# Gated attention with a top-k low-rank layer on 8 cores: second tile's energies by halves of the array, and where the low parts of b, one division and two skip products are done

## The chip, the cores and the metric

One Trainium2 chip, all 8 cores, each with its own batches; nothing passes between cores. The metric is the device time in microseconds of the slowest core. TensorE multiplies, VectorE, ScalarE and GpSimd do the rest, and each takes its instructions in the order written; semaphores order the engines among themselves.

## The reference, cut to what matters

```
x = x + tanh(g_xattn) * xattn(layernorm(x), ctx)
x = x + tanh(g_ffn)   * ffn(layernorm(x))

xattn:  q = Wq u;  k = Wk c;  v = Wv c                  # per batch, 64 channels
        attention = softmax(q^T k / sqrt(64))           # 512 x 128
        return Wskip u + attention applied to v
ffn:    scores = xf Wr^T;  top 16 of 64, softmax -> G   # 0 for the others
        h = einsum('nd,krd->nkr', xf, A)                # 64 x 16 hidden
        return 2 * einsum('nkr,kdr->nd', h * G, B)
```

x is (32, 64, 512), the context (32, 64, 128), all float32.

## The kernel before, in words

A core has four batches. Two batches of 64 channels are stacked to a tile of 128 partitions; there are two tiles (t = 0 and 1), each 128 x 512, cut into four chunks of 128 columns (q = 0 to 3). The whole program is straight-line code with an order written out by hand for every engine; nothing plans it.

**Attention.** Wq and Wk are first multiplied together, and the result with the context gives g (ps_g). ScalarE copies g into a block-diagonal matrix g_bd of 256 columns, one head (b = 0 and 1, one batch each) per diagonal block, which VectorE has cleared. `energies` (L670) multiplies a chunk of the normalised tile with g_bd: 128 tokens by two heads of 128. `largest` (VectorE) takes the negated maximum of each head, `exps` (ScalarE, L339) the exponentials with their sums, `reciprocals` (VectorE) the inverse of the sums, `divide` (GpSimd, L275; the last one VectorE, L465) the normalised probabilities. `turn_prob` (L694) transposes them on TensorE into PSUM, `copy_pt` (VectorE and ScalarE) copies them out, `attend` (L711) multiplies them with v, one 64-row half of the output for each head, on top of what `skip` (L685) has put there. `add_x_*` and `center` make the second layer norm's input xf, and `turn_xf` transposes it. `keep_busy` (L814) issues small products on constants that nothing reads.

**The second layer.** Every float32 factor of a large product is split into a high part, a copy rounded to fp32r by ScalarE, and a low part, the difference, by VectorE or GpSimd; products are high by high, high by low and low by high. `hidden` (L766) does this for a (four groups g, halves n of 128 rows, parts 0 to 2 for the three products); part 0 of group 0 goes chunk by chunk, as the turned xf comes in. `score`, `turn_scores`, `find_top`, `make_gates` and `turn_gates` make the gates between hidden groups. `multiply` (VectorE) scales the hidden values by gates in PSUM, `high_hg` (ScalarE) and `low_hg` (VectorE) split them, `project_first` (L796) and `project_last` (L808) multiply with b, and `finish` adds x and stores.

**Low parts of b.** Of the eight chunks j of b, VectorE makes 0 to 3 in two instructions of 1024 columns and chunk 7 in one of 512 (`low_b`, L582, from b_raw and b_hi, both in SBUF); GpSimd makes 4 to 6 (L286). ScalarE's `split_b` makes b_hi two chunks at a time.

Of the kernel before, what the change touches and what calls it, by code (L numbers as in the profile page):

```python
# [6 lines left out]
F32 = mybir.dt.float32  # L7
# [6 lines left out]
P = 128  # L14
# [6 lines left out]
def build_program(batches, C, N, M, K, RANK):  # L21
# [56 lines left out]
    table_warm = sb("table_warm", [P, 1])  # L78
    qk_product = sb("qk_product", [P, C])
# [8 lines left out]
    g_bd = sb("g_bd", [P, TILES, 2, M])  # L88
# [44 lines left out]
    pt_parts = [[(0, 1), (2, 3)], [(0, 1), (2,), (3,)]]  # L133
# [22 lines left out]
    ps_out = [[bank[5][:, 0:N // 2], bank[5][:, N // 2:N]], [bank[7][:, 0:N // 2], bank[1][:, 0:N // 2]]]  # L156
    gate_exp = [bank[5][:, 0:K], bank[6][:, 0:K]]
# [59 lines left out]
    last_norm_made = sem("last_norm_made")  # L217
    norm_made = sems("norm_made")
# [8 lines left out]
    gates_made = sems("gates_made")  # L227
    hg_made = sem("hg_made")
# [3 lines left out]
    with stack, nc.Block() as block:  # L232
# [24 lines left out]
        def _(pool):  # L257
# [17 lines left out]
            def divide(t, q):  # L275
                pool.wait_ge(rec_made[t], q + 1)
                nc.gpsimd.tensor_tensor(prob_n[t][:, q], prob[t][:, q], prob_rec[t][:, q].unsqueeze(2).to_broadcast([P, 2, M]),  # L277
                                        ALU.mult).then_inc(norm_made[t], 1)
# [20 lines left out]
            divide(0, 1)  # L299
            divide(0, 2)  # L300
            divide(0, 3)
            for q in range(CHUNKS - 1):
                divide(1, q)
# [14 lines left out]
        def _(act):  # L318
# [20 lines left out]
            def exps(t, q):  # L339

                act.wait_ge(max_made[t], q + 1)
                for b in range(2):
                    w = nc.scalar.activation(prob[t][:, q, b, :], ps_e[t][q][:, b * M:(b + 1) * M], ACT.Exp,  # L343
                                             bias=minus_max[t][:, q, b:b + 1], accum_out=ps_e[t][q][:, 2 * M + b:2 * M + b + 1])
                w.then_inc(exp_made[t], 1)

            def copy_pt(t, part):
                first, last = pt_parts[t][part][0], pt_parts[t][part][-1]
                act.wait_ge(pt_made[t], part + 1)
                nc.scalar.activation(prob_t[t][:, first:last + 1].rearrange("p q b n -> p (q b n)"),  # L350
                                     ps_pt[t][part][:, 0:(last - first + 1) * 2 * P], ACT.Copy).then_inc(pt_copied_act[t], 1)
# [37 lines left out]
            for t in range(TILES):  # L389
                act.wait_ge(g_made[t], 1)  # L390
                for b in range(2):
                    own = slice(b * C, (b + 1) * C)
                    w = nc.scalar.activation(g_bd[own, t, b, :], ps_g[t][own, 0:M], ACT.Copy)
                w.then_inc(g_copied[t], 1)
            exps(0, 0)
            act.wait_ge(vs_in, 16)
            nc.scalar.activation(tanh_g[:], g_both, ACT.Tanh).then_inc(tanh_made, 1)
            act.wait_ge(tanh_made, 1)
            nc.scalar.activation(skip_w[:], ws_bd, ACT.Copy, scale=tanh_g[:, 0:1]).then_inc(skip_w_made, 1)
# [3 lines left out]
            act.wait_ge(v_made, 1)  # L403
            nc.scalar.activation(v[:].rearrange("p t c -> p (t c)"), ps_v[:, 0:TILES * P], ACT.Copy,
                                 scale=tanh_g[:, 0:1]).then_inc(v_copied, 1)
            for q in range(CHUNKS):
                exps(1, q)
# [526 lines left out]
```

## Time and profile before

| | |
|---|---|
| time, median of 3 runs | 51.82 us (50.67 to 51.90) |
| profiled execution | 50.73 us, span of the slowest core 49.1 us |
| spans of the 8 cores | 48.1 to 49.1 us, granted clock 0.999 to 1.000 |
| busy: TensorE products | 43.7 us, 89% |
| busy: weight loads | 37.3 us, 76% |
| busy: VectorE, ScalarE, GpSimd | 29.8, 25.4, 21.6 us |
| DMA | 5.79 MB, mean 118 GB/s; the stores of the result land 2.1 us after issue (median) |

All times are microseconds from the span's start on the slowest core, unless another core is named. Busy time of products includes tails that overlap the next one, so the distance between starts says more than the duration. A float32 product shows as two instructions. "Idle before" is the time in which an engine did nothing just ahead of an instruction, with what ended it; "issue" means that the profile shows nothing that it waited for.

### The profile page before, as it was taken

What the parts mean: (1) busy time and instruction counts of PE and PEld (TensorE: products, weight loads), DVE (VectorE), ACT (ScalarE), POOL (GpSimd) and SP (SyncE); (2) the same over time, 40 slices, a digit from 0 to 9 for tenths busy, and PEclk for the clock granted to TensorE, in tenths of its full rate; (3) what the DMA queues carried; (4) which work ended last, traced back from release to release, by engine and by line L of the source; (5) the groups of instructions that cost most, each with busy time, mean ns of one, the idle gap of its engine ahead of it and who ended that gap; (6) DMA issues with size and microseconds to landing.
All of it is one profiled execution on the core that took longest, in us unless ns stands there. A gap on an engine that the chain in (4) does not pass through costs nothing.

```text
span 49.1 us, 1166 instructions; the slowest of 8 cores (48.1 to 49.1 us)
## 1 busy us (share of the span) xinstructions
PE 43.7 (89%) x331; PEld 37.3 (76%) x331; DVE 29.8 (61%) x90; ACT 25.4 (52%) x73; POOL 21.6 (44%) x31
## 2 busy tenths in 40 slices
PE   1998966999999999999999999999999999999400
PEld 1995755888766556779999999999667889999300
DVE  0300625997877695995879999899998205030120
ACT  0092360699799968799999994794030000000000
POOL 2300040041997693090789999999940000000000
PEclk9999999999999999999999999999999999999999
DMA  0189698899999999500000000000000000333002
GB/s 0 13 235 239 140 148 168 321 395 364 310 297 337 354 357 317 230 20 0 0 0 0 13 0 0 7 0 0 0 0 0 0 0 13 111 103 107 0 22 92
DMA packets 3031, 5.79 MB, mean 118 GB/s; under 512 B 336, under 2 KB 1872, under 8 KB 3024
## 3 DMA queue, kind: packets, MB, share of 16 engines
q1 hardware_dynamic: 2592, 5.31, 36.4%
q10 hardware_dynamic: 432, 0.39, 2.5%
q8 instruction: 3, 0.05, 0.3%
q14 instruction: 4, 0.03, 0.3%
HBM read 5.18 MB, written 0.52 MB: 116 GB/s over the span
## 4 chain that ended last, share of the span: by engine, by line
PE 78%; DMA 8%; issue 3%; DVE 2%; POOL 1%; ACTq 1%; DVEq 0%; POOLq 0%
PE bank L780 9%; DMA x_sb<-x 8%; PE bank L659 8%; PE bank L792 8%; PE bank L785 8%; PE bank L661 8%; PE bank L660 8%; PE bank L682 8%; PE bank L723 5%; PE bank L692 4%; PE bank L708 4%; PE bank L732 3%; PE bank L817 2%; PE bank L750 2%; POOL rstd L267 1%
## 5 line engine op out<-in xcount | busy, mean ns | idle before, releaser
L659 PE MATMUL bank<-b_hi,hgt_hi 128*128 128x256 f32 (+1 forms) x24 | 7.7, 322 | 0.1
L661 PE MATMUL bank<-b_hi,hgt_lo 128*128 128x256 f32 (+1 forms) x24 | 7.7, 319 | 0.0
L660 PE MATMUL bank<-b_lo,hgt_hi 128*128 128x256 f32 (+1 forms) x24 | 7.7, 319 | 0.0
L817 PE MATMUL bank<-const-bfloat16-1.0 128*128 128x128 bf16 x67 | 6.3, 258 | 1.1 <-PEq L32 1.1
L817 PEld LDWEIGHTS bank<-const-bfloat16-1.0 128*128 128x128 bf16 x67 | 5.4, 118 | 1.5 <-issue 1.2
L343 ACT ACTIVATE prob<-bank,minus_max 128x128 f32<-128x128 f32 x16 | 5.2, 404 | 2.4 <-DVE minus_max L462 2.4
L284 POOL TENSOR_TENSOR a_lo<-a_raw,a_hi 128x512 fp32r<-128x512 f32 x4 | 6.0, 1538 | 0.0
L590 DVE TENSOR_TENSOR result<-bank,signed_x 128x256 f32<-128x256 f32 x4 | 1.6, 422 | 7.0 <-PE bank L661 7.0
L659 PEld LDWEIGHTS bank<-b_hi,hgt_hi 128*128 128x128 f32 x24 | 4.5, 188 | 0.8 <-issue 0.5
L661 PEld LDWEIGHTS bank<-b_hi,hgt_lo 128*128 128x128 f32 x24 | 4.5, 188 | 0.4
L288 POOL TENSOR_TENSOR b_lo<-b_raw,b_hi 128x512 fp32r<-128x512 f32 x3 | 4.8, 1614 | 0.0
L660 PEld LDWEIGHTS bank<-b_lo,hgt_hi 128*128 128x128 f32 x24 | 4.5, 188 | 0.3
L780 PE MATMUL bank<-xft_hi,a_hi 128*128 128x256 f32 x32 | 4.7, 286 | 0.0
L277 POOL TENSOR_TENSOR prob_n<-prob,prob_rec 128x256 f32<-128x256 f32 x7 | 4.1, 612 | 1.4 <-DVE prob_rec L474 1.4
L267 POOL TENSOR_TENSOR rstd<-mean_var,minus_half 128x1 f32<-128x1 f32 x2 | 1.1, 550 | 8.1 <-DVE mean_var L454 8.1
L682 PE MATMUL bank<-g_bd,xn 128*128 128x256 f32 x16 | 3.9, 387 | 0.8 <-DVE xn L458 0.8
L792 PE MATMUL bank<-xft_hi,a_lo 128*128 128x256 f32 x32 | 4.5, 284 | 0.0
L785 PE MATMUL bank<-xft_lo,a_hi 128*128 128x256 f32 x32 | 4.5, 284 | 0.0
L780 PEld LDWEIGHTS bank<-xft_hi,a_hi 128*128 128x128 f32 x32 | 4.1, 188 | 0.3 <-issue 0.2
L585 DVE TENSOR_TENSOR b_lo<-b_raw,b_hi 128x1024 fp32r<-128x1024 f32 (+1 forms) x3 | 4.2, 1408 | 0.0
L383 ACT ACTIVATE hgt_hi<-bank 128x512 fp32r<-128x512 f32 x4 | 2.4, 598 | 3.5 <-DVE bank L568 3.5
L785 PEld LDWEIGHTS bank<-xft_lo,a_hi 128*128 128x128 f32 x32 | 4.1, 189 | 0.0
(93 smaller groups left out, 84.1 us busy)
## 6 DMA issues: line engine op xcount, KB each, us to landing
b_raw<-b SPq DMA_DIRECT2D x4, 512.0 KB, 12.9
a_raw<-a SPq DMA_DIRECT2D x3, 512.0 KB, 9.1
a_raw<-a SPq DMA_DIRECT2D x2, 256.0 KB, 7.2
out<-result SPq DMA_DIRECT2D x4, 128.0 KB, 2.1
x_sb<-x ACTq DMA_DIRECT2D x3, 128.0 KB, 4.1
vs_sb<-vs SPq DMA_DIRECT2D x1, 129.0 KB, 5.8
qkc_sb<-qkc SPq DMA_DIRECT2D x1, 128.0 KB, 3.3
x_sb<-x SPq DMA_DIRECT2D x1, 128.0 KB, 5.0
```

The costliest lines, as they stand in the source:

```text
L284: nc.gpsimd.tensor_tensor(a_lo[:, g, chunks], a_raw[:, g, chunks], a_hi[:, g, chunks].bitcast(F32), ALU.subtract).then_inc(a_lo_made, 1)
L288: nc.gpsimd.tensor_tensor(b_lo[:, j], b_raw[:, j], b_hi[:, j].bitcast(F32), ALU.subtract).then_inc(b_lo_made, 1)
L343: w = nc.scalar.activation(prob[t][:, q, b, :], ps_e[t][q][:, b * M:(b + 1) * M], ACT.Exp, bias=minus_max[t][:, q, b:b + 1], accum_out=ps_ ...
L585: nc.vector.tensor_tensor(b_lo[:, own], b_raw[:, own], b_hi[:, own].bitcast(F32), ALU.subtract).then_inc(dve_b_lo_made, 1)
L659: nc.tensor.matmul(dst, hi_l, hi_r, start=start, stop=False)
L660: nc.tensor.matmul(dst, hi_l, lo_r, start=False, stop=False)
L661: return nc.tensor.matmul(dst, lo_l, hi_r, start=False, stop=stop)
L682: nc.tensor.matmul(ps_e[t][q][:, 0:2 * M], xn[t][:, q * P:(q + 1) * P], g_bd[:, t].rearrange("p b m -> p (b m)"), start=True, stop=True).t ...
L780: nc.tensor.matmul(dst, a_hi[:, g, c, own], xft_hi[:, c], start=n == 0 and c == 0, stop=False)
L785: nc.tensor.matmul(dst, a_hi[:, g, c, own], xft_lo[:, c], start=False, stop=False)
L792: w = nc.tensor.matmul(dst, a_lo[:, g, c, own], xft_hi[:, c], start=False, stop=n == 1 and c == CHUNKS - 1)
L817: nc.tensor.matmul(unused[:, 0:P], ones, ones, start=True, stop=True)
```

## The change

* Tile 1's energies: instead of one product of 128 rows and 256 columns per chunk, `energies_last` issues two of 64 rows and 128 columns, one for each head, into different banks. A unit u of tile 1 is now one head of two chunks, not two heads of one. g of tile 1 is copied in one piece to g_last. The last `turn_prob` and `attend` go by head.
* Banks: ps_pt's second part lies in bank 3, the first half of ps_y of tile 1 in bank 6.
* Order on TensorE: skip(1,1) ahead of the first turn_prob, skip(1,0) behind it.
* The division of tile 0, chunk 1, is two scaled copies by ScalarE, between its copy of v and the exponentials of tile 1.
* VectorE copies one constant column into copied_zero right after its first memset.
* Two hidden products of part 2 (low a, chunk 0) stand after chunk 1 of part 0.
* ScalarE copies b_raw's chunks 0 to 3 to PSUM (`copy_b`), and VectorE subtracts b_hi from there, chunk by chunk (`low_b_first`); ScalarE's split_b(2) stands behind high_hg(1).

```diff
-    g_bd = sb("g_bd", [P, TILES, 2, M])
+    g_bd = sb("g_bd", [P, 2, M])
+    g_last = sb("g_last", [P, M])
-    ps_pt = [[bank[5], bank[6]], [bank[5], bank[6], bank[0]]]
+    ps_pt = [[bank[5], bank[3]], [bank[5], bank[3], bank[0]]]
-    ps_y = [[ps_y_first[:, 0:N // 2], ps_y_first[:, N // 2:N]], [bank[3][:, 0:N // 2], bank[1][:, 0:N // 2 + 1]]]
+    ps_y = [[ps_y_first[:, 0:N // 2], ps_y_first[:, N // 2:N]], [bank[6][:, 0:N // 2], bank[1][:, 0:N // 2 + 1]]]
+    def unit(ap, t, u):
+        return ap[:, u] if t == 0 else ap[:, slice(u // 2 * HALVES, (u // 2 + 1) * HALVES), u % 2]
+    ps_b = [bank[1], bank[6]]
...
@@ GpSimd
             divide(0, 0)
-            divide(0, 1)
             divide(0, 2)
             divide(0, 3)
...
@@ ScalarE
+            def divide_by_act():
+                act.wait_ge(rec_made[0], 2)
+                for i in range(2):
+                    w = nc.scalar.activation(prob_n[0][:, 1, i], prob[0][:, 1, i], ACT.Copy, scale=prob_rec[0][:, 1, i:i + 1])
+                w.then_inc(act_norm_made, 1)
+            def copy_pt_last(b):
+                act.wait_ge(pt_made[1], 2 + b)
+                nc.scalar.activation(prob_t[1][:, HALVES:CHUNKS, b], ps_pt[1][1 + b][:, 0:HALVES * P].rearrange("p (q n) -> p q n", n=P),
+                                     ACT.Copy).then_inc(pt_copied_act[1], 1)
+            def copy_b(j):
+                if j == 0:
+                    act.wait_ge(scores_copied, 1)
+                elif j == 1:
+                    act.wait_ge(gates_made[1], 1)
+                else:
+                    act.wait_ge(dve_b_lo_made, j - 1)
+                nc.scalar.activation(ps_b[j % 2][:], b_raw[:, j], ACT.Copy).then_inc(b_copied, 1)
...
+            copy_v()
+            divide_by_act()
+            exps(1, 0)
...
             split_b(0)
+            copy_b(0)
             split_b(1)
-            split_b(2)
+            copy_b(1)
             copy_gates()
+            copy_b(2)
             high_hg(0)
             high_hg(1)
+            split_b(2)
+            copy_b(3)
+            high_hg(2)
             split_b(3)
-            high_hg(2)
             high_hg(3)
...
@@ VectorE
             nc.vector.memset(g_bd[:], 0.0).then_inc(zeroed, 1)
+            nc.vector.tensor_copy(copied_zero[:], nc.const_aps.tensor(0.0, (P, 1), F32))
...
+            def low_b_first(j):
+                dve.wait_ge(b_copied, j + 1)
+                nc.vector.tensor_tensor(b_lo[:, j], ps_b[j % 2][:], b_hi[:, j].bitcast(F32), ALU.subtract).then_inc(dve_b_lo_made, 1)
...
             largest(1, 2)
+            largest(1, 3)
             reciprocals(1, 0)
-            largest(1, 3)
             copy_pt(0, 0, 0)
...
-            low_b(0)
+            low_b_first(0)
             multiply(0)
             multiply(1)
+            low_b_first(1)
             low_hg(0)
             multiply(2)
-            low_b(1)
+            low_b_first(2)
             low_hg(1)
+            low_b_first(3)
             multiply(3)
             low_hg(2)
             low_hg(3)
-            low_b(3, 1)
+            low_b_last()
...
@@ TensorE
+            def energies_last(q):
+                if q == 0:
+                    pe.wait_ge(g_copied[1], 1)
+                if q < 2:
+                    pe.wait_ge(xn_made[1], q + 1)
+                if q == 2:
+                    pe.wait_ge(rec_made[0], 3)
+                for b in range(2):
+                    own = slice(b * C, (b + 1) * C)
+                    w = nc.tensor.matmul(ps_e[1][q // HALVES * 2 + b][:, q % HALVES * M:(q % HALVES + 1) * M],
+                                         xn[1][own, q * P:(q + 1) * P], g_last[own], start=True, stop=True)
+                if q % 2 == 1:
+                    w.then_inc(e_made[1], 1)
...
                 if (t, s) == (1, 0):
-                    pe.wait_ge(rec_made[1], 1)
+                    pe.wait_ge(rec_made[0], 4)
...
+                pe.wait_ge(norm_made[t], 2 * part + 1 + t)
+                if (t, part) == (0, 0):
+                    pe.wait_ge(act_norm_made, 1)
+                if t == 0 and part == 0:
+                    pe.wait_ge(v_copied, 1)
+                elif t == 0:
+                    pe.wait_ge(rec_made[1], 1)
...
+            def turn_prob_last(b):
+                if b == 0:
+                    pe.wait_ge(norm_made[1], 3)
+                    pe.wait_ge(pt_copied_act[0], 1)
+                else:
+                    pe.wait_ge(last_norm_made, 1)
+                for n in range(HALVES):
+                    w = nc.tensor.transpose(ps_pt[1][1 + b][:, n * P:(n + 1) * P], prob_n[1][:, HALVES + n, b, :], ident[:])
+                w.then_inc(pt_made[1], 1)
...
+            energies_last(3)
+            skip(1, 1)
             turn_prob(0, 0)
             skip(1, 0)
             turn_prob(0, 1)
-            skip(1, 1)
             attend(0, 0)
             turn_prob(1, 0)
             attend(0, 1)
-            turn_prob(1, 1)
-            turn_prob(1, 2)
+            turn_prob_last(0)
+            turn_prob_last(1)
             attend(1, 0)
-            attend(1, 1)
-            attend(1, 2)
+            attend(1, 1, [0])
+            attend(1, 1, [1])
             turn_xf(0, 0)
             turn_xf(0, 1)
-            keep_busy(7, bank[6])
+            keep_busy(7, bank[3])
...
-                        for c in range(CHUNKS):
+                        for p, c in ((0, 0), (0, 1), (2, 0), (0, 2), (0, 3)):
                             for n in range(2):
-                                hidden(g, n, part, [c])
+                                hidden(0, n, p, [c])
+                    elif (g, part) == (0, 2):
+                        for n in range(2):
+                            hidden(0, n, 2, range(1, CHUNKS))
```

## Rows read from the trace of the kernel before

**Rows 1.** stretches (us): busy us by engine (instructions), granted clock, DMA share, GB/s.
```profile
0.00:7.77 7.77, 5.62 (x63) 4.92 (x63) 2.10 (x7) 2.80 (x7) 1.29 (x9) 1.00 0.65 130
...
21.18:22.40 1.22, 1.22 (x9) 1.09 (x9) 0.97 (x4) 1.12 (x3) 0.98 (x1) 1.00 0.02 7
...
22.40:34.20 11.80, 11.80 (x102) 11.80 (x101) 10.71 (x34) 10.19 (x17) 10.48 (x11) 1.00 0.01 2
```

**Rows 2.** chain that ended last (start us, us, what), from 11.88 us.
```profile
11.88 1.78 PE bank L682 x8
...
14.87 0.44 PE bank L708 x4
...
15.75 0.58 PE bank L723 x4
...
18.09 1.12 PE bank L723 x12
...
19.97 0.41 PE bank L817 x7
...
21.22 1.34 PE bank L780 x8
...
23.52 0.95 PE bank L785 x8
...
35.81 0.08 issue
...
38.92 0.23 PE bank L659
```

**Rows 3.** timeline of TensorE, 64-row products (start us, us, what).
```profile
5.62 0.39 PE L832 MATMUL bank<-ctx_sb,qk_product 64*64 64x128 f32 x4
```

**Rows 4.** timeline of ScalarE, around its edits.
```profile
10.00 0.40 ACT L399 ACTIVATE skip_w<-vs_sb,tanh_g 128x128 f32<-128x128 f32 x1
...
13.04 0.37 ACT L343 ACTIVATE prob<-bank,minus_max 128x128 f32<-128x128 f32 x1 [0.36 <-DVE minus_max L462]
...
17.96 0.66 ACT L350 ACTIVATE prob_t<-bank 128x256 f32<-128x256 f32 x2 [0.41 <-PE bank L708]
...
18.51 0.91 ACT L357 ACTIVATE xf<-signed_x,minus_x_sum 128x256 f32<-128x256 f32 x2
...
20.75 0.95 ACT L362 ACTIVATE xft_hi<-bank 128x128 fp32r<-128x128 f32 x3 [0.30 <-PE bank L732]
...
27.67 2.00 ACT L337 ACTIVATE b_hi<-b_raw 128x1024 fp32r<-128x1024 f32 x2
...
29.75 0.38 ACT L379 ACTIVATE gates_t<-bank 128x256 f32<-128x256 f32 x1
...
31.04 1.20 ACT L383 ACTIVATE hgt_hi<-bank 128x512 fp32r<-128x512 f32 x2 [0.90 <-DVE bank L568]
```

**Rows 5.** timeline of VectorE; the first row is core 3's first COPY.
```profile
14.31 0.42 DVE L480 COPY prob_t<-bank 128x256 f32<-128x256 f32 x1 [0.36 <-issue]
...
12.52 1.25 DVE L462 TENSOR_REDUCE minus_max<-bank 128x2 f32<-128x256 f32 x3
...
14.65 0.42 DVE L480 COPY prob_t<-bank 128x256 f32<-128x256 f32 x1 [0.24 <-issue]
...
16.08 0.68 DVE L469 TENSOR_TENSOR prob_n<-prob,prob_rec 128x256 f32<-128x256 f32 x1
...
17.02 0.69 DVE L480 COPY prob_t<-bank 128x512 f32<-128x512 f32 x1 [0.27 <-PE bank L708]
...
17.63 0.68 DVE L486 SCALAR_TENSOR_TENSOR signed_x<-bank,x_sb 128x512 f32<-128x512 f32 x1
...
31.73 0.69 DVE L574 TENSOR_TENSOR hgt_lo<-bank,hgt_hi 128x512 fp32r<-128x512 f32 x1 [0.20 <-ACT hgt_hi L383]
```

**Rows 6.** low b by line: ns min/median/max, first and last start, forms.
```profile
L585 DVE TENSOR_TENSOR b_lo<-b_raw,b_hi x3: 683/1448/2092, 28.9 to 37.6; 128x1024 fp32r<-128x1024 f32 x2, 128x512 fp32r<-128x512 f32 x1
...
L288 POOL TENSOR_TENSOR b_lo<-b_raw,b_hi x3: 1286/1290/2267, 31.4 to 33.9; 128x512 fp32r<-128x512 f32 x3
```

More of the change, by code:

```diff
@@ L217, in build_program @@
     last_norm_made = sem("last_norm_made")
+    act_norm_made = sem("act_norm_made")
     norm_made = sems("norm_made")
@@ L227, in build_program @@
     gates_made = sems("gates_made")
+    b_copied = sem("b_copied")
     hg_made = sem("hg_made")
@@ L298, in _ @@
             divide(0, 0)
-            divide(0, 1)
             divide(0, 2)
             divide(0, 3)
-            for q in range(CHUNKS - 1):
-                divide(1, q)
+            divide(1, 0)
+            divide(1, 1)
+            divide(1, 2)
             low_a0(0)
@@ L337, in split_b, with exps @@
                 nc.scalar.activation(b_hi[:, own], b_raw[:, own], ACT.Copy).then_inc(b_hi_made, 1)
[L339 to L344, printed above, removed]
-                w.then_inc(exp_made[t], 1)
[L347 to L351, printed above, removed]
+            def exps(t, u):
+                act.wait_ge(max_made[t], u + 1)
+                for i in range(2):
+                    w = nc.scalar.activation(unit(prob[t], t, u)[:, i], ps_e[t][u][:, i * M:(i + 1) * M], ACT.Exp,
+                                             bias=unit(minus_max[t], t, u)[:, i:i + 1], accum_out=ps_e[t][u][:, 2 * M + i:2 * M + i + 1])
+                w.then_inc(exp_made[t], 1)
@@ L388, in _ @@
             act.wait_ge(zeroed, 1)
[L389 to L394, printed above, removed]
+            act.wait_ge(g_made[0], 1)
+            for b in range(2):
+                own = slice(b * C, (b + 1) * C)
+                w = nc.scalar.activation(g_bd[own, b, :], ps_g[0][own, 0:M], ACT.Copy)
+            w.then_inc(g_copied[0], 1)
+            act.wait_ge(g_made[1], 1)
+            nc.scalar.activation(g_last[:], ps_g[1][:, 0:M], ACT.Copy).then_inc(g_copied[1], 1)
             exps(0, 0)
[L396 to L399, printed above, removed]
+            make_skip_w()
             exps(0, 1)
@@ L402, in _ @@
             exps(0, 3)
[L403 to L407, printed above, removed]
-            copy_pt(0, 1)
+            copy_v()
+            divide_by_act()
+            exps(1, 0)
+            exps(1, 1)
+            exps(1, 2)
+            exps(1, 3)
+            copy_pt_first()
             high_a0(0)
             high_a0(1)
-            act.wait_ge(wr_in, 16)
-            nc.scalar.activation(wr_hl[:, :, 0], wr_raw[:], ACT.Copy).then_inc(wr_hi_made, 1)
-            copy_pt(1, 1)
-            copy_pt(1, 2)
+            high_wr()
+            copy_pt_last(0)
+            copy_pt_last(1)
             center(0, 0)
@@ L835, in _ @@
             for q in range(CHUNKS):
-                energies(0, q)
+                energies_first(q)
+            pe.wait_ge(constants_made, 4)
             value(0)
@@ L842, in _ @@
             keep_busy(4, bank[3])
-            for q in range(CHUNKS):
-                energies(1, q)
-            pe.wait_ge(constants_made, 4)
+            energies_last(0)
+            energies_last(1)
+            energies_last(2)
+            energies_last(3)
+            skip(1, 1)
             turn_prob(0, 0)
```

110 lines of the change are left out of this document (58 added, 52 removed).

## The prediction

> **What bounds the kernel now.** I read the chain that ended last first, then stretches, then each engine's timeline where the edits lie. From 22.40 us to the last product TensorE works without a pause: 11.80 of 11.80 us busy, full clock (2.4 GHz level) [rows 1]. Eight products of 256 columns take 0.95 us there [rows 2], and the only later pause is 0.08 us at 35.81 us [rows 2]. So the end moves by what moves the first hidden product (21.22 us in the chain), by the pauses between its eight products, and by that 0.08 us. Those eight take 1.34 us where the same number takes 0.95 us [rows 2]; in their stretch weight loads fill 1.09 of 1.22 us while products look busy only because their tails overlap [rows 1]. They wait for ScalarE's copies of the turned second tile, begun at 20.75 us and 0.95 us long [rows 4]. About 0.27 us of the extra 0.39 us lies between the second and the third chunk, the rest is the last product's tail.
>
> Ahead of that three engines pass work to each other: TensorE from 11.88 us (energies 1.78 us, then turning and attending in groups such as 0.58 us) [rows 2], ScalarE (exponentials from 13.04 us, transposed-probability copies at 17.96, centring at 18.51) [rows 4], VectorE (maxima at 12.52, copies from 14.65, last division at 16.08, copy at 17.02, sum at 17.63) [rows 5].
>
> **The change, part by part.**
>
> *Energies of tile 1 as pairs over 64 partitions.* Removed: 8 instructions, 1.78 us [rows 2]. Added: 16 of half the columns on half the rows. The nearest row is a pair of 64-row products of 128 columns: its four instructions span 0.39 us with the last one's tail, of which one alone is 0.27 us (0.39 us holds 0.12 us of later starts), so a pair occupies about 0.12 + 0.11 = 0.23 us [rows 3]; I take 0.25, four pairs 1.00 us. A change between whole and partial tiles of the array costs 0.15 us: attending is 0.43 us of work (two heads side by side, each two instructions of 256 columns; eight of whole height take 1.78 us, so 0.22 or less for each) in 0.58 us, and four transposes between products of their own kind take 0.44 us [rows 2]. Twice 0.15 gives 1.30 us, 0.5 us less than now. Bounds: no overlap, 1.78 + 0.30 = 2.08 us (0.3 worse); perfect overlap without drain, 0.85 us (0.9 better). The Trainium skill (TensorE: Matmul & The Clock Gate, Part 3, The mechanism) has tiles on separate row groups run side by side, a few ns apart; by that a pair is 0.21 us, the stage 1.15 us, and the end is the same, as TensorE is not what decides next.
>
> The first maximum now needs two pairs: 11.72 (11.88 less a tail of 0.16) + 0.15 + 0.5 + tail 0.16, about 12.6 us against 12.52 now. Then four maxima at 0.42 us (three are 1.25 [rows 5]) run to 14.3 us, the reciprocal of the first unit, then the copy of turned probabilities.
>
> *Other skip order.* skip(1,1) before the first turn, skip(1,0) after it, other banks: the same two products. What vanishes is the wait of skip(1,0) for the first reciprocal of tile 1, about 0.3 us; the second turn takes over that wait, and at 14.5 us it is met. With the pairs, TensorE has turned the second part at about 14.95 us instead of 15.31.
>
> *One divide by ScalarE.* GpSimd loses one of seven divisions. ScalarE gains two scaled copies of 128 columns: the nearest row is 0.40 us with a pointer scale (skip_w) [rows 4], overlapping to 0.3 us each, so 0.6 us between the copy of v and the exponentials. There are 0.36 us of idle there now, ahead of 13.04 [rows 4], so all exponentials of tile 1, and what stands behind them on ScalarE (pt copy, a0, wr, pt copies, centring), start 0.2 us later. Bounds 0 and 0.4 us. Its waiter, the first turn, wants it at 13.6 us and has it at 13.3. GpSimd, one division lighter, is never later than now, so nobody waits longer for it.
>
> *One-column copy at the start.* VectorE's first COPY starts 0.24 us after anything it could wait for ("issue"), on another core 0.36 us [rows 5]. If it is a first-use cost, it moves to where VectorE waits for x. Worth 0.24 us on VectorE at 14.65, zero if it isn't. The smaller memset and the three instead of four g copies on ScalarE lie ahead of the wait for the normalised x: nothing.
>
> *Sum up to the hidden products.* VectorE: the copies at 14.4 and 14.85, the second done at 15.25, where now the first only starts at 14.65 [rows 5]. attend(0,0) starts at 15.3 instead of 15.75, turn_prob(1,0) ends 16.5 (16.92 now). The last division starts 16.25 (+0.17), its successor, the copy at 17.02, at 16.85 as that copy waited 0.34 us for TensorE, and the sum follows 0.6 us behind: 17.45 instead of 17.63. ScalarE, 0.2 us late, has spent its idle 0.41 us ahead of 17.96 [rows 4] and does the last copies at 17.7 and 18.0, centring at 18.3 instead of 18.51. The last attend is now one head behind the other, 256 columns each; it can't start before the second copy, about 18.4 us, and ends near 18.9 instead of 19.21. Turning tile 0 ends 19.77, the seven filler products (0.41 us [rows 2]) keep their length and end at 20.17 instead of 20.37, ScalarE's copies start 20.55. So 0.20 us of the 0.5 arrive. Bounds 0 (fillers and centring stay) and 0.35 us (VectorE's end).
>
> *Moved pair.* Two products of low a, chunk 0, go into the 0.27 us pause; 2 x 0.119 = 0.24 us leave the later group. Their operand stands in GpSimd's queue right behind the last division; nothing waits. Bounds 0 and 0.27 us; 0.24 taken.
>
> *PSUM copies.* VectorE's low parts of b now: 1.45 and 2.09 us for 1024 columns, 0.68 for 512 [rows 6]; GpSimd's own of 512 columns are 1.29 us but 2.27 us when VectorE's falls into one [rows 6]. After: four of 512 columns with one operand in PSUM, like the low part of hg, 0.69 us (0.60 apart) with GpSimd busy [rows 5]. The Trainium skill (SBUF — State Buffer, Who interferes with whom) says that a VectorE instruction with one SBUF input doesn't contend with GpSimd; the trace agrees at 0.69 us. ScalarE pays four copies of 512 columns: 0.60 us (PSUM source, nearest) to 1.0 us (1024 columns, two in 2.00, surely above) [rows 4]; 0.60 taken. Two stand ahead of the copy of the turned gates: it comes at 29.7 us, as now (29.75 [rows 4]), since ScalarE was free from 29.67 (second and third split, 27.67 + 2.00 [rows 4]) and all before it is 0.2 us earlier and 1.0 us shorter (the third split moves behind). From there VectorE needs two multiplications, low b, low hg, multiplication, low b, low hg, each 0.60: low hg(1) is ready at 34.4, and its product, now at 35.89 after the pause, wants it at 35.4. So the 0.08 us goes. The third split ends at 33.1 instead of 29.67; GpSimd's three low b then run 33.1 to 36.9, the last wanted at 38.2 (its product stands at 38.92 with a tail of 0.16 [rows 2], less 0.52): 1.3 us to spare. No DMA or queue is touched.
>
> **Sum.** 0.20 + 0.24 + 0.08 = 0.52 us off the profiled execution: 50.73 - 0.52 = 50.2 us (span 48.6). The three runs shown reach from 50.67 to 51.90, their median 51.82 is 1.09 above the profiled execution; a median placed like it would be 51.3. I forecast the sum.
>
> **Rivals.**
> 1. The early gain is absorbed: pairs without overlap (0.3 us longer) or ScalarE later than 0.35 us. For: the fillers and ScalarE's row are rigid. Against: ScalarE's 0.41 us idle at 17.55. It leaves 0.32 us at most, or 0.2: 50.4 to 50.55.
> 2. Everything TensorE saves arrives (0.5 pairs, 0.3 wait, less the fillers' slack): hidden products 0.7 us earlier, 50.73 - 1.02 = 49.7. Against: VectorE's and ScalarE's chains.
> 3. Costly PSUM copies: at 1.0 us each, the gates copy is 0.9 us late, low hg(2) 0.3 us late for product 4: 50.5. Slower than before only above 1.3 us a copy.
> 4. Slower: the clock falls. TensorE, faster now, pauses about 0.35 us ahead of attend(0,0) and again near 18.2 us, and has used half of its rows before. Eight products would take 1.9 instead of 0.95 us at the 1.2 GHz level; a stretch of 1.05 us costs the 0.52 us gained, 2 us give 51.2. Against: the clock stayed at 1.00 through 2.15 us without products in the first 7.77 [rows 1].
> 5. The moved pair doesn't fit (the pause shrank): 50.45.
>
> **Numbers.** Forecast 0.50; rival 1 0.16; rival 2 0.12; rival 3 0.06; rival 4 0.07; rival 5 0.09. Own range of the likeliest 49.95 to 50.5. Range 49.7 to 51.4: rival 2 at the low end, rival 4 and a median like the one before at the high end. Two per cent (1.0 us) is about what a measurement of this kernel can tell from no change: faster by more 0.10 (49.7 is 2.0% under 50.73, so most of rival 2), slower 0.05 (the longer stretches of rival 4), within it the other 0.85. Only the very low end of the range is outside two per cent.
>
> **What would show it.** Energies of tile 1 in 1.2 to 1.35 us; first exponential of tile 1 at 13.2 to 13.3; no issue gap at the first pt copy; hidden products starting 0.2 us earlier (against the first energies) and no pause between chunks; low b of VectorE at 0.69 us, none of GpSimd's at 2.27; no pause at the third product of b. Wrong if ScalarE's copies to PSUM exceed 1 us, the pairs take over 1.8 us, or the clock shows under 1.

## The result, and the profile after

The changed kernel takes 49.25 us (median of 6 runs, 49.14 to 49.63). The kernel before took 51.86 us beside it (6 runs, 50.67 to 52.05). The ratio is 0.971 with a 95% interval of 0.964 to 0.978. Ratios are taken from executions in which no core or die fell behind the others, and where an experiment below has too few of them it has no ratio, and only the distances inside its profile are compared. The two profiled executions, 50.73 and 49.14 us, differ by 1.59 us, where 0.52 us was forecast.

To see where 1.59 us went I cut the span by starts of instructions, so that neither the arrival of x nor a product's tail enters. E is the first product of the energies, H the first hidden product, B the first product of b (512 columns), Q the first of 256 columns in `project_last`. Each entry is the median over the 8 cores of one profiled execution.

| distance, us | before | after | gain | forecast |
|---|---|---|---|---|
| E to H (attention) | 13.41 | 13.38 | 0.03 | 0.20 |
| H to B (hidden) | 13.01 | 12.68 | 0.33 | 0.24 |
| B to Q (24 products of 512 columns) | 5.98 | 5.60 | 0.38 | 0.08 |
| Q to the last product (47 steps) | 5.56 | 5.33 | 0.23 | 0 |
| last product to VectorE's last addition | 0.75 | 0.38 | 0.37 | 0 |

The gains add up to 1.34 us, as on the two slowest cores themselves (38.71 to 37.37 us from E to the last addition). The other 0.25 us lie outside: x arrived 0.05 earlier, the end behind the last addition is 0.10 shorter (2.62 to 2.52), and the time around the span 0.09 (1.63 to 1.54). No edit is known to touch these three.

First the stretches of the slowest core, core 1 (columns as in [rows 1]).

```profile
21.10:22.30 1.20, 1.20 (x11) 1.20 (x11) 0.97 (x4) 1.11 (x3) 0.99 (x1) 1.00 0.03 10
22.30:33.93 11.63, 11.63 (x101) 11.62 (x100) 10.21 (x36) 11.13 (x21) 7.58 (x9) 1.00 0.01 1
```

The first row answers to the 1.22 us of [rows 1]: weight loads now fill it (1.20 of 1.20, where 1.09 of 1.22 were filled), with 11 products instead of 9. The granted clock stays at 1.00, the 2.4 GHz level, in every stretch of the span. In 22.30 to 33.93 ScalarE does 11.13 us of work (10.19 in 11.80 before), VectorE 10.21 (10.71) and GpSimd 7.58 (10.48). ScalarE has four copies more. GpSimd has no less to do: its low parts of b begin 1.6 us later, so a part of them falls behind this stretch, and two of its subtractions no longer take 2.27 us instead of 1.29 (below).

Next the chain that ended last, of the changed kernel (start us, us, what).

```profile
11.81 1.12 PE bank L748 x16
12.92 0.05 DVE minus_max L512
...
21.15 0.66 PE bank L854 x4
21.80 0.23 PE bank L868 x2
22.03 0.45 PE bank L854 x4
...
33.93 0.23 PE bank L714
34.16 0.23 PE bank L715
...
44.87 0.13 PE bank L716
...
45.04 0.04 issue
45.09 0.42 DVE result L643
```

Three things are to be seen. The energies of tile 1 (L748) take 1.12 us where [rows 2] has 1.78, but right behind them the chain leaves TensorE for VectorE. The moved pair (L868 x2) stands between two groups of L854 with no pause. And between the last product and the last addition (L643) there is almost nothing, while the chain of the kernel before has a gap there, and another one in its products of b:

```profile
35.57 0.23 PE bank L661
35.81 0.08 issue
35.89 0.47 PE bank L659
...
46.07 0.41 issue
46.48 0.42 DVE result L590
```

The forecast used the row of 0.08 us and passed over the two rows that turned out larger: the 0.47 us of a product whose neighbours have 0.23, and 0.41 us of "issue" at the very end. TensorE's timeline of the same kernel gives the starts (start us, us, what).

```profile
35.41 0.40 PE L661 MATMUL bank<-b_hi,hgt_lo 128*128 128x512 f32 x1
35.89 0.47 PE L659 MATMUL bank<-b_hi,hgt_hi 128*128 128x512 f32 x1
36.20 0.40 PE L660 MATMUL bank<-b_lo,hgt_hi 128*128 128x512 f32 x1
```

From 35.41 to 36.20 are 0.79 us where two steps of 0.233 make 0.47. The pause is 0.32 us on this core, not 0.08 (over the 8 cores B to Q has 0.38 more than in the changed kernel): the chain puts its pieces end to end and counts the full latency of a product that started late as work.

The attention stage of the changed kernel, ScalarE's timeline ([rows 4] of the kernel before):

```profile
12.39 0.79 ACT L376 ACTIVATE prob_n<-prob,prob_rec 128x128 f32<-128x128 f32 x2
13.09 0.37 ACT L350 ACTIVATE prob<-bank,minus_max 128x128 f32<-128x128 f32 x1
...
17.71 0.66 ACT L387 ACTIVATE prob_t<-bank 128x256 f32<-128x256 f32 x2
18.25 0.91 ACT L394 ACTIVATE xf<-signed_x,minus_x_sum 128x256 f32<-128x256 f32 x2
...
27.50 0.58 ACT L409 ACTIVATE bank<-b_raw 128x512 f32<-128x512 f32 x1
```

and VectorE's ([rows 5]):

```profile
12.57 1.42 DVE L512 TENSOR_REDUCE minus_max<-bank 128x2 f32<-128x256 f32 x4
14.45 0.42 DVE L530 COPY prob_t<-bank 128x256 f32<-128x256 f32 x1 [0.34 <-PE bank L774]
...
19.30 0.43 DVE L548 SCALAR_TENSOR_TENSOR signed_x<-bank,x_sb 128x257 f32<-128x257 f32 x1 [0.34 <-PE bank L797]
19.84 0.74 DVE L555 TENSOR_SCALAR xf<-signed_x,minus_x_sum 128x128 f32<-128x128 f32 x3
...
39.64 0.90 DVE L643 TENSOR_TENSOR result<-bank,signed_x 128x256 f32<-128x256 f32 x2 [2.12 <-PE bank L716]
```

VectorE's timeline of the kernel before has, for the sum of tile 1's second half (19.30 above) and for the first two additions of the result (39.64 above):

```profile
19.38 0.43 DVE L498 SCALAR_TENSOR_TENSOR signed_x<-bank,x_sb 128x257 f32<-128x257 f32 x1 [0.16 <-DVE signed_x L494]
...
40.43 0.76 DVE L590 TENSOR_TENSOR result<-bank,signed_x 128x256 f32<-128x256 f32 x2 [2.11 <-PE bank L661]
```

TensorE's timeline of the changed kernel where the last attend ends:

```profile
17.17 0.66 PE L784 MATMUL bank<-ident,prob_n 128*128 128x128 f32 x4
17.76 1.37 PE L797 MATMUL bank<-prob_t,v 128*64 128x256 f32 x8
19.06 0.66 PE L806 MATMUL bank<-ident,xf 128*128 128x128 f32 x4
...
20.28 0.87 PE L806 MATMUL bank<-ident,xf 128*128 128x128 f32 x4 [0.16 <-DVE xf L555]
21.09 0.71 PE L854 MATMUL bank<-xft_hi,a_hi 128*128 128x256 f32 x4
```

and the one row of the kernel before that answers to 19.06:

```profile
19.16 0.80 PE L732 MATMUL bank<-ident,xf 128*128 128x128 f32 x4
```

The first hidden product starts at 21.09 us. Before it was 21.18 [rows 1], with x 0.05 us later: 0.03 to 0.04 us are left of everything that the front edits saved.

Last, the low parts of b in the changed kernel (ns min/median/max, as in [rows 6]):

```profile
L634 DVE TENSOR_TENSOR b_lo<-bank,b_hi x4: 678/679/681, 28.7 to 34.1; 128x512 fp32r<-128x512 f32 x4
L295 POOL TENSOR_TENSOR b_lo<-b_raw,b_hi x3: 1294/1297/1302, 33.0 to 35.5; 128x512 fp32r<-128x512 f32 x3
```

No instruction of 2.09 us on VectorE or of 2.27 on GpSimd [rows 6] is left.

### The profile page after: what moved, and what is told of

The parts are those of the page before. It is cut to its first block, busy times and chain, and to the rows that moved or that the text cites. A ratio compares the mean times of both kernels' runs of the same rounds, so it can differ in the third digit from the quotient of the medians.

```text
span 47.6 us, 1190 instructions; the slowest of 8 cores (47.0 to 47.6 us)
## 1 busy us (share of the span) xinstructions
PE 42.9 (90%) x335; PEld 37.1 (78%) x335; DVE 28.3 (60%) x93; ACT 27.3 (57%) x78; POOL 19.1 (40%) x30
## 4 chain that ended last, share of the span: by engine, by line
PE 77%; DMA 7%; DVE 5%; issue 3%; DVEq 0%
PE bank L854 8%; PE bank L868 8%; PE bank L859 8%; PE bank L716 8%; PE bank L715 8%; PE bank L714 8%; DMA qkc_sb<-qkc 7%; PE bank L797 5%; PE bank L893 5%; PE bank L734 4%; PE bank L748 2%; PE bank L760 2%; PE bank L908 2%; PE bank L824 2%; PE bank L806 2%
## 5 line engine op out<-in xcount | busy, mean ns | idle before, releaser
L643 DVE TENSOR_TENSOR result<-bank,signed_x 128x256 f32<-128x256 f32 x4 | 1.7, 425 | 6.3 <-PE bank L716 6.2
L291 POOL TENSOR_TENSOR a_lo<-a_raw,a_hi 128x512 fp32r<-128x512 f32 x4 | 5.0, 1290 | 0.0
L295 POOL TENSOR_TENSOR b_lo<-b_raw,b_hi 128x512 fp32r<-128x512 f32 x3 | 3.8, 1298 | 2.7 <-ACT b_hi L344 2.7
L868 PE MATMUL bank<-xft_hi,a_lo 128*128 128x256 f32 x32 | 4.7, 283 | 0.0
L854 PE MATMUL bank<-xft_hi,a_hi 128*128 128x256 f32 x32 | 4.6, 283 | 0.0
L284 POOL TENSOR_TENSOR prob_n<-prob,prob_rec 128x256 f32<-128x256 f32 x6 | 3.5, 612 | 1.8 <-DVE prob_rec L524 1.8
L854 PEld LDWEIGHTS bank<-xft_hi,a_hi 128*128 128x128 f32 x32 | 4.1, 189 | 0.2 <-issue 0.2
L344 ACT ACTIVATE b_hi<-b_raw 128x1024 fp32r<-128x1024 f32 x4 | 4.2, 1050 | 0.0
L868 PEld LDWEIGHTS bank<-xft_hi,a_lo 128*128 128x128 f32 x32 | 4.1, 189 | 0.0
L512 DVE TENSOR_REDUCE minus_max<-bank 128x2 f32<-128x256 f32 x8 | 3.0, 412 | 1.0 <-PE bank L734 0.9
```

Of the source, the lines that this page charges most:

```text
L284: nc.gpsimd.tensor_tensor(unit(prob_n[t], t, u), unit(prob[t], t, u), unit(prob_rec[t], t, u).unsqueeze(2).to_broadcast([P, 2, M]), ALU.mu ...
L291: nc.gpsimd.tensor_tensor(a_lo[:, g, chunks], a_raw[:, g, chunks], a_hi[:, g, chunks].bitcast(F32), ALU.subtract).then_inc(a_lo_made, 1)
L295: nc.gpsimd.tensor_tensor(b_lo[:, j], b_raw[:, j], b_hi[:, j].bitcast(F32), ALU.subtract).then_inc(b_lo_made, 1)
L344: nc.scalar.activation(b_hi[:, own], b_raw[:, own], ACT.Copy).then_inc(b_hi_made, 1)
L854: nc.tensor.matmul(dst, a_hi[:, g, c, own], xft_hi[:, c], start=n == 0 and c == 0, stop=False)
L868: w = nc.tensor.matmul(dst, a_lo[:, g, c, own], xft_hi[:, c], start=False, stop=n == 1 and c == CHUNKS - 1)
```

## The experiments

The questions: what made the products of `project_last` start every 113.4 ns on average instead of 118.3 (Q to last) and shortened the hidden stage by 0.10 us more than the pair can; what took 0.37 us from the tail; why the attention edits brought nothing; and what each edit is worth by itself. before_pad, after_unshifted, after_no_copy and after_pair_back ran on one chip. before_copy, after_low_b_back, low_b_back_no_copy and front_before ran on another, where cores 0 to 3 were granted a clock of about 0.98, so only cores 4 to 7 are used. after_all_shifted, after_divide_back and after_wr_late ran on a third, where several cores were granted 0.94 to 0.99, and their B to Q isn't compared. All other distances are medians over 8 cores.

**before_pad: the kernel before, with one unused column.** The column takes 32 bytes of each partition, where `copied_zero` has them in the changed kernel, and the tensors declared behind it move by 32 bytes: xft and hgt do, a and b, declared ahead of it, don't.

```diff
+    pad = sb("pad", [P, 1])
     qk_product = sb("qk_product", [P, C])
```

> The kernel before with one more on-chip tensor of one column that nothing uses, which moves every tensor behind it by 32 bytes, as copied_zero does in the changed kernel. Theory A (the address of the tiles sets the distance between products of 256 columns): the distance in project_last falls from 119 to 114 ns, the last product's result reaches VectorE about 0.36 us sooner, and the time falls by 0.6 to 0.9 us (ratio 0.983 to 0.988). Rival B (the distance comes from the edits to instructions, not from addresses): 119 ns, ratio 1.00.

Measured: 113.4 to 113.6 ns a step on six cores (117.8 on two), Q to last 5.33 us: the gain of that stage without any other edit. H to B 12.90 instead of 13.01. But B to Q grew to 6.07, so that H to Q is 18.98 where it was 19.00: what the hidden stage gained, the pause in front of the third chunk of b took. The tail stayed at 0.75, so the part of the expectation that put it down to the places was wrong. One run gave 50.50 us, beside 50.43 to 50.73 of the kernel before; there is no ratio. The last rows of its chain on core 4:

```profile
45.19 0.13 PE bank L662
...
45.36 0.41 issue
45.78 0.42 DVE result L591
```

**after_unshifted: the changed kernel with `copied_zero` declared last,** so that nothing is moved.

```diff
-    copied_zero = sb("copied_zero", [P, 1])
     qk_product = sb("qk_product", [P, C])
...
+    copied_zero = sb("copied_zero", [P, 1])
```

> The changed kernel with copied_zero declared last, so that all other tensors keep the address they have before the change, modulo 64 bytes; the copy into it stays. Theory A: product distance back at 119 ns in project_last, 0.6 to 0.9 us slower than the changed kernel, ratio to before 0.983 to 0.988. Rival B: as the changed kernel, ratio 0.971, 114 ns.

Measured: 118.5 ns a step, Q to last 5.57 (+0.24), H to B 12.79 (+0.11), the rest as in the changed kernel. 49.50 to 49.73 us, ratio to before 0.981 (0.975 to 0.987). So about 0.34 us of the gain come from where the operands lie, half of what was expected, since the tail has another cause. Here it does reach the end, because the pause at b is gone.

**after_all_shifted: the changed kernel with one more unused column ahead of all tensors,** so that both operands move together, from place 32 to place 0 modulo 64 bytes.

```diff
+    pad = sb("pad", [P, 1])
     qkc = sb("qkc_sb", [P, 2 * C + M])
```

> The changed kernel with an unused column ahead of all tensors: both operands of every large product move by 32 bytes, so they lie at 0 modulo 64 where the changed kernel has 32, and in both kernels the two operands of a product agree modulo 64. Theory E (products of 256 columns are fast when both operands lie at the same place modulo 64 bytes): 113.4 ns per product in project_last as in the changed kernel. Theory R (the stationary operand has to lie at 32 modulo 64): 118.3 ns as before.

Measured: 113.4 ns (113.6 on two cores), H to B 12.68 to 12.78. The one run took 51.06 us (kernel before: 50.66 to 51.17): on the slowest core x came 1.3 us later than in the changed kernel, and E to H took 13.89. Counting the columns gives for the kernel before a_hi, a_lo, b_hi, b_lo at 32 and xft and hgt at 0 modulo 64 bytes; for the changed one all at 32; here all at 0. So it isn't a matter of one good place: the products are faster when both operands stand at the same one. Only shifts by 32 bytes were tried, so modulo 64 isn't told from a larger power of two: by the same count the operands of the fast kernels also lie 64 bytes apart modulo 128.

**after_no_copy: the changed kernel without the one-column copy,** its tensor kept.

```diff
-            nc.vector.tensor_copy(copied_zero[:], nc.const_aps.tensor(0.0, (P, 1), F32))
```

> The changed kernel without the one-column copy; its tensor stays declared. If a first COPY costs VectorE 0.24 us, the copy of the first turned probabilities starts about 0.24 us after its releaser's usual distance, attend(0,0) 0.1 to 0.24 us later, and the time is 0.05 to 0.2 us longer than the changed kernel's. Rival (the gap had another cause, the address shift or the order): no gap, same time. Theory A expects 114 ns in project_last here; if the instruction itself made the gain of the late stages, it is 119 ns.

Measured: E to H 13.53 (+0.15), all other distances as in the changed kernel within 0.04, tail 0.38. 49.34 and 49.52 us, ratio 0.978 (0.970 to 0.986). The copy at the start is worth 0.15 us in this front.

**before_copy: the kernel before with the one-column copy alone,** its tensor last, so that no operand moves.

```diff
+    copied_zero = sb("copied_zero", [P, 1])
...
             nc.vector.memset(g_bd[:], 0.0).then_inc(zeroed, 1)
+            nc.vector.tensor_copy(copied_zero[:], nc.const_aps.tensor(0.0, (P, 1), F32))
```

> The kernel before with the one-column copy alone; its tensor is declared last, so no address changes. Theory P (VectorE's instruction stream stalls once for about 0.4 us at a fixed place, its 180th instruction, and in the kernel before that is the last addition): every instruction moves back by one, the stall falls into a wait, the last product to last addition takes 0.38 instead of 0.75 us; 119 ns per product in project_last stay; time 0.3 to 0.4 us lower, ratio about 0.993. The first COPY's gap of 0.24 us goes, but nothing waits for it here, so the stretch from the first energies to the first hidden product stays at 13.40. Rival (the late tail comes from the PSUM copies or from the other order of ScalarE): tail 0.75 us, ratio 1.00.

Measured: E to H 13.41, no gain at all in the old front, though VectorE's first COPY starts 6.74 us after E instead of 6.88 and has no idle ahead of it; B to Q 5.92 to 6.06 and 118.2 ns as before; tail 0.38 instead of 0.75. One run of 50.61 us beside 50.48 to 51.21 of the kernel before, no ratio. The end of its chain on core 4:

```profile
45.11 0.13 PE bank L663
...
45.29 0.04 issue
45.33 0.42 DVE result L592
```

The gap of 0.41 us is 0.04 here, and the only difference is one instruction of VectorE 35 us earlier. So the gap hangs on the number of instructions ahead of the last addition. In program order, with the waits counted, it is VectorE's 180th instruction in the kernel before and in before_pad, the 181st here and the 185th in the changed kernel.

**after_pair_back: the moved pair back in its group.**

```diff
-                        for p, c in ((0, 0), (0, 1), (2, 0), (0, 2), (0, 3)):
+                        for p, c in ((0, 0), (0, 1), (0, 2), (0, 3)):
...
-                            hidden(0, n, 2, range(1, CHUNKS))
+                            hidden(0, n, 2, range(CHUNKS))
```

> The changed kernel with the two moved products back in their place. Theory (they fill the pause): a pause of about 0.27 us between the second and third chunk of the first hidden part again, 0.24 us slower than the changed kernel. Rival (the pause had gone for another reason): same time.

Measured: H to B 12.90 (+0.22), all else unchanged but for one core with 117.8 ns a step; one run of 49.57 us, no ratio. The pair is worth what was forecast.

**after_low_b_back: the PSUM copies undone,** with the old order of `split_b`, `high_hg` and the low parts.

```diff
-            copy_b(0)
...
-            low_b_first(0)
+            low_b(0)
...
-            low_b_first(2)
+            low_b(1)
...
-            low_b_first(3)
...
```

> The changed kernel with the PSUM copies undone: low parts of b in two instructions of 1024 columns from SBUF, ScalarE's order as before. Theory (the copies take the wait of the third chunk of b away): from the first product of b to the first of project_last 5.95 to 6.2 instead of 5.60 us, 0.35 to 0.5 us slower than the changed kernel. My forecast's own size, 0.08 us, is the rival. Theory P expects a tail of 0.38 us (last addition is instruction 181), the rival that the PSUM copies made it short expects 0.75.

Measured: B to Q 6.25 (+0.65), H to B 12.77, together 19.01 where the kernel before has 19.00 and the changed one 18.28; tail 0.39. The pause is longer than the expectation had it (5.95 to 6.2 from B to Q). 50.19 to 50.64 us, ratio 0.988 (0.982 to 0.994). VectorE's timeline on core 5 shows the second long instruction back, as long as in [rows 6], and the chain beside it the pause:

```profile
31.93 2.13 DVE L631 TENSOR_TENSOR b_lo<-b_raw,b_hi 128x1024 fp32r<-128x1024 f32 x1
```

```profile
33.98 0.69 DVE hgt_lo L620
34.67 0.24 issue
34.91 0.47 PE bank L705
```

This and before_pad give the clearest reading of the case. As long as VectorE's chain of gates, low b and low hg is as it was, the third chunk comes at a fixed time, H to Q is 18.96 to 19.01 us, and neither the pair nor the places of the operands in the hidden stage move the end.

**low_b_back_no_copy: the same, without the one-column copy.**

```diff
-            nc.vector.tensor_copy(copied_zero[:], nc.const_aps.tensor(0.0, (P, 1), F32))
```

> The kernel after_low_b_back without the one-column copy, so VectorE's last addition is its 180th instruction as in the kernel before. Theory P: the tail is 0.75 us again, 0.37 us more than in after_low_b_back, and together with the first COPY's gap (0.13 us before the hidden products) the kernel is 0.5 us slower than that. Rival (the place in the instruction stream doesn't matter): tail 0.38 us, 0.13 us slower.

Measured: E to H 13.52, H to Q 18.96 (12.51 + 6.45), tail 0.75 again: the last addition is the 180th once more. 50.31 to 51.00 us, ratio 1.0005 (0.995 to 1.006). Pair, energies, skip order, division and places together are worth nothing measurable once PSUM copies and one-column copy are gone: Q to last is still 0.23 shorter, of which the new front takes 0.11 back.

**front_before: the attention stage as before,** with the one-column copy, the pair and the PSUM copies kept: energies of tile 1 by whole chunks, old banks, old skip order, all divisions by GpSimd and VectorE.

```diff
-            energies_last(3)
-            skip(1, 1)
+            energies(1, 3)
             turn_prob(0, 0)
             skip(1, 0)
             turn_prob(0, 1)
+            skip(1, 1)
...
```

> The changed kernel with the attention stage as before: whole energies of tile 1, old banks, old skip order, GpSimd divides chunk 1, attend by chunks; one-column copy, moved pair and PSUM copies stay. Theory (the front edits brought nothing that reaches the hidden products): 13.40 us from the first energies to the first hidden product as in both kernels, time as the changed kernel's within 0.1 us. My forecast's rival: 0.2 us slower, 13.6 us.

Measured on cores 4 to 7: E to H 13.41, H to B 12.77, B to Q 5.60, 113.4 ns, tail 0.38; one run of 49.72 us, no ratio. So the three edits of the attention stage bring 0 to 0.03 us. Without the one-column copy they even cost 0.12 (13.53 in after_no_copy, 13.41 in the kernel before).

**after_divide_back: the division of tile 0, chunk 1, back on GpSimd.**

```diff
             divide(0, 0)
+            divide(0, 1)
...
             copy_v()
-            divide_by_act()
...
```

> The changed kernel with the division of chunk 1 back on GpSimd. My forecast: ScalarE starts the exponentials of tile 1 0.05 to 0.2 us sooner, but GpSimd delivers chunk 3 of tile 0 about 0.5 us later, so the second turn starts later, and the stretch from the first energies to the first hidden product grows by 0 to 0.3 us. Rival (the division on ScalarE costs more than it saves): the stretch shrinks by 0.1 us or more.

Measured: E to H 13.38 to 13.42 on all cores. Nothing, in either direction: the exponentials of tile 1 start 5.39 us after E, as in the changed kernel (5.37). One run of 50.01 us, no ratio. (Its steps aren't compared: cores 2 and 3 had a granted clock of 0.94, with 133.4 ns a step.)

**after_wr_late: ScalarE makes the high part of Wr behind its centring instead of ahead of the last two copies,** to take 0.5 us out of ScalarE's way.

```diff
-            high_wr()
             copy_pt_last(0)
             copy_pt_last(1)
             center(0, 0)
             center(0, 1)
+            high_wr()
```

> The changed kernel with one move on ScalarE: the high part of Wr goes from ahead of the last two copies of turned probabilities to behind the centring of tile 0, where ScalarE has 0.44 us of idle. Theory (the last attend, and with it the sum of tile 1 and the hidden products, waits for ScalarE's second copy, which stands behind the high part of Wr): the copies start 0.1 to 0.2 us sooner, 13.2 to 13.3 instead of 13.38 us from the first energies to the first hidden product, 0.1 to 0.2 us faster than the changed kernel. Rival (VectorE or the filler products set the start): 13.38 us, same time.

Measured: E to H 13.66, 0.28 us worse; two runs of 50.58 and 50.93 us, no ratio. Three timelines of its core 2 tell why, ScalarE's first:

```profile
17.77 0.66 ACT L387 ACTIVATE prob_t<-bank 128x256 f32<-128x256 f32 x2 [0.41 <-PE bank L784]
```

then VectorE's:

```profile
19.91 1.02 DVE L555 TENSOR_SCALAR xf<-signed_x,minus_x_sum 128x128 f32<-128x128 f32 x3
```

and GpSimd's:

```profile
19.67 0.73 POOL L313 TENSOR_TENSOR wr_hl<-wr_raw,wr_hl 128x256 fp32r<-128x256 f32 x1 [1.40 <-ACT wr_hl L370]
```

The copies didn't start earlier: ScalarE now idles 0.41 us for TensorE's last turn (L784). And the low part of Wr, now late on GpSimd, runs from 19.67 to 20.40, across VectorE's centring, which takes 1.02 us for three instead of 0.74: the first of the three takes 0.56 us instead of 0.29, and the second starts as GpSimd ends. E to H grew by that same 0.28 us.

## Why the prediction was right or wrong, step by step

**Front, 0.20 us forecast, 0.03 measured: this step failed.** The pairs did what was forecast: from their first start at 11.74 to the next product at 12.83 us are 1.09 us, less than the 1.30 of the sum (1.78 before), so each pair took about 0.23 us and the changes of tile about 0.15. The Trainium skill (TensorE: Matmul & The Clock Gate, Part 3, The mechanism) has products on separate row groups overlap, a few ns apart. The trace agrees: the two of a pair start 7 ns apart. The exponentials started at 13.09 instead of the forecast 13.2 to 13.3; ScalarE's division wasn't in their way, as after_divide_back starts them no sooner. VectorE's first copy of turned probabilities came at 14.45, forecast 14.4; attend(0,0) at 15.42, forecast 15.3, by starts. But that copy, 6.73 us after E, is as early in before_copy (6.74), in the old order: what it gained came from the one-column copy and not from the pairs. What failed is the last link, the last attend. I took the second copy as ready at about 18.4 and the end as "near 18.9 instead of 19.21". But 19.21 is where the chain of the kernel before puts the end, with a product's tail in it, and 18.9 was a sum of starts. Measured, the last eight products run from 17.76 until turn_xf starts at 19.06; before, turn_xf started at 19.16. One head stands behind the other, waits for ScalarE's second copy, and then takes two instructions of 256 columns, where before only a product of 128 columns for each head was left. ScalarE's second copy ends at 18.37 us (17.71 + 0.66) instead of 18.62 (17.96 + 0.66 [rows 4]), 0.25 earlier; from there to the end of the last attend are 0.76 us (19.13) instead of 0.59 (19.21 [rows 2]). So the new grouping gives back 0.17 of the 0.25, and another 0.05 is the earlier x. VectorE's next sum then waits 0.34 us for TensorE (19.30), where before it came behind VectorE's own sum (19.38). This is read from the two traces; no run changes the grouping alone. The fillers weren't the bound. The same step had "bounds 0 (fillers and centring stay)", and 0 is what came.

**Moved pair, 0.24 forecast, 0.22 measured** (after_pair_back): right. The operand was there, no pause formed.

**The pause at b, 0.08 forecast, 0.32 to 0.38 measured: the mechanism right, the term too small by a factor of four or more.** VectorE's PSUM subtractions took 0.68 us (forecast 0.69), ScalarE's copies 0.58 (0.60), the gates came at 29.49 (29.7), low hg(1) was done at 34.23 (34.4), GpSimd's three ran from 33.04 to 36.84 (33.1 to 36.9), and B to Q is 24 steps of 233.3 ns with no pause. The size was read from the chain's "issue" row. The 0.47 us beside it belonged to it, and with the earlier hidden stage the pause would have grown further, to 0.65 us (after_low_b_back). The forecast says nothing on that either: of its sum, the 0.24 of the pair reached the end only because the PSUM copies were there.

The Trainium skill (SBUF — State Buffer, Who interferes with whom) has VectorE and GpSimd exclude each other on one shared pair of ports, and only there. The traces agree. In the kernel before, both of VectorE's subtractions of 1024 columns from two SBUF operands began inside one of GpSimd's: the one of 1.45 us 0.37 us before GpSimd's end, the one of 2.09 us 1.01 us before it. Without that rest both take 1.08 us, and the subtraction of GpSimd behind each took 2.27 us instead of 1.29. With a PSUM operand 512 columns took 0.68 us with GpSimd at work, and GpSimd stayed at 1.29 to 1.30. The centring of after_wr_late (above) waited in the same way.

**Not in the sum: the places of the operands, 0.34 us.** "The same two products", "keep their length": every duration was carried over from the kernel before, and a new tensor of 4 bytes was not asked for its effect. It moved the 256-column products from 118.3 to 113.4 ns (0.23 us in `project_last`) and took 0.11 from the hidden stage.

**Not in the sum: the tail, 0.37 us.** The profile showed 0.41 us of "issue" ahead of VectorE's last addition, in every core of the kernel before; I listed "the only later pause" as the one at 35.81, which was false.

**The one-column copy,** forecast 0.24 or 0: VectorE's first COPY comes 0.14 to 0.15 us earlier with it in either front, but the stage gets shorter by 0 in the old one (before_copy) and by 0.15 in the new one (after_no_copy). By its two side effects, instruction count and shift of addresses, it brings more than by its purpose.

**The division** was forecast at 0.2 us of delay on ScalarE, absorbed later; no delay shows (after_divide_back).

**The rivals.** Rival 1 came true at its place (the early gain was absorbed) but neither of its two causes did: the pairs overlap and ScalarE wasn't late. Rival 2 gave 49.7, the nearest time, for a reason that the trace refutes: nothing of TensorE's 0.7 us arrived. Rival 3 is refuted by 0.58 us a copy, rival 4 by the clock of 1.00 in every stretch, rival 5 by after_pair_back. The measured 49.25 lies below the low end of 49.7. The causes of that are three terms at the late stages, of 0.30, 0.34 and 0.37 us, of which two were readable in the chain and one was not. The chance of 0.85 for a change within two per cent rested on the sum; the ratio of 0.971, with its whole interval, is outside two per cent, to which the forecast gave 0.10. That the kernel got faster by more than the sum is luck in good part: 0.71 of the 1.34 us are side effects of a new tensor and a new instruction that the sum held at nothing.

**How the terms go together.** Alone, before_pad moves the end by its 0.23 us of `project_last` only, before_copy by the tail (0.37). Taken out of the changed kernel, the PSUM copies cost 0.73 us of H to Q (19.01 to 18.28), the place 0.35, the pair 0.22, the copy 0.15. These add up to 1.45 us, where the whole gain without the tail's 0.37 is 0.97: the terms aren't independent, and the PSUM copies are what lets the pair and the places in the hidden stage through.

## What to carry to other kernels

Compare starts with starts: an "issue" row in the chain is a lower bound of a pause, and a product with twice the latency of its neighbours just behind it holds the rest of it. A gain ahead of a stage whose pace another engine sets is worth nothing until that engine is relieved, so relieve it first and ask what was hidden behind it. Before crediting an edit that adds a tensor or an instruction, try the tensor and the instruction by themselves: both operands of a product at the same place modulo 64 bytes and one more instruction on an engine were worth 0.34 and 0.37 us here.

## What the runs showed of the hardware that I had not expected

* A step of 256 columns takes 118.3 ns when the two operands lie 32 bytes apart modulo 64, and 113.4 ns when both lie at 0 or both at 32 (before_pad, after_unshifted, after_all_shifted). Products of 512 columns are 233.3 ns apart either way. Of the 80 cores profiled with equal places, nine kept 117.8 ns, in six of the kernels (two of them in before_pad, none in the changed kernel), and two ran at 133.4 ns at a granted clock of 0.94; why the nine did stays open.
* VectorE's last addition comes 0.75 us behind the last product's start when it is the engine's 180th instruction (kernel before, before_pad, low_b_back_no_copy) and 0.38 us when it is the 181st, 184th or 185th (before_copy and after_low_b_back, after_no_copy, the changed kernel and front_before). The gap doesn't vanish, it moves to where it costs less. In before_copy the 180th instruction is the wait ahead of the last addition, in which VectorE has nothing to do anyway. In the changed kernel it lies between the first two additions: the second starts 0.47 us behind the first instead of 0.34 (0.90 us for the two instead of 0.76), and in after_no_copy and after_unshifted alike. So every kernel here fits a pause of about 0.4 us at that place in the program. What makes it is not shown; that it has to do with how instructions are fetched is a guess.
* With the one-column copy at the start, VectorE's first COPY of turned probabilities starts 6.73 to 6.74 us after E, without it 6.88, in both orders (the changed kernel and before_copy; after_no_copy and the kernel before). That this is a first-use cost fits the numbers; what it consists of no run shows.
* VectorE and GpSimd, both with two SBUF operands, run one after the other: VectorE's 1024 columns take 1.08 us plus whatever was left of GpSimd's instruction (0.37 and 1.01 us in the kernel before).
* Not measured: the products of 512 columns cut into two of 256. By the two steps, 24 x 233.3 ns against 48 x 113.4 ns, it would save an estimated 0.16 us, if the loads of weights keep up.
